# A delta-rule attention and mixture-of-experts kernel on eight cores: another form of the triangular inverses, of the moving averages and of the token lists, and other places for the first expert's weights

## What was changed

- Inverse: with F = A - I and X starting as I + A^T, each of six steps computes F' = X^T F (TensorE, copied by ScalarE) and X = 2X + F'^T X (TensorE, VectorE), in 14 steps numbered 0 to 13. The transposed squares are gone.
- Moving average: v is kept with channels on the partitions; VectorE runs the recurrence itself by a scan of 512 tokens for each half of the channels, with the last column of the unit before as its start. GpSimd rounds the result, and TensorE transposes it back per chunk; v is transposed too (`vt`). The convolution of v has 8 products of 512 columns in place of 32 of 128.
- One more PSUM bank is in the rotation (3 for 2). The place table has new numbers.
- Lists of experts 1 to 7: the one-hot is 128 wide, and which of the 4 blocks a token is in is put into the right-hand table.
- Expert 0's weights: no longer loaded during the output projection. They come as f32, w1 once the output projection's stores are done, w2 after the first gather, and are rounded by ScalarE (w1) and VectorE (w2). The loads of w1 pieces 4 and 5 stand behind the first gather.
- Start: the constants are loaded first; the first head's three weights come as f32 and are rounded on chip.
- The host lays all weights and the transposed input out so that each partition's part is contiguous. The scaling of the output weights moves from VectorE to GpSimd.

```diff
-    g.d["rot"] = Rot((6, 7))
+    g.d["rot"] = Rot((6, 7, 3))
...
+def pe_V(g, T, n, ct):
+    h, i = UNITS[n][0], 4 + ct
+    ps = g.PS[g.rot.take(T, ("V", n, ct), g.a_V, n, ct)]
+    T.wait_ge(g.v_P.sem, g.v_P.at(n, i))
+    for j in range(4):
+        mm = T.matmul(ps[:, 0:512], g.dg[h % 2][:, 512 * i + 128 * j:512 * i + 128 * (j + 1)],
+                      g.pre[:, 516 * i + j:516 * i + j + 512], start=(j == 0), stop=(j == 3))
...
+def pe_vt(g, T, n):
+
+    b = g.rot.take(T, ("vt", n), g.a_vt, n)
+    T.wait_ge(g.a_V.sem, g.a_V.at(n, 1))
+    for c in range(4):
+        for ct in range(2):
+            mm = T.transpose(g.PSb[b][:, 256 * c + 128 * ct:256 * c + 128 * (ct + 1)],
+                             g.vt[n % 2][:, 512 * ct + 128 * c:512 * ct + 128 * (c + 1)], g.c_identb[:, :])
...
-MT = (0, 512, 896, 1152, 1280)
...
+def dve_mt(g, V, n, k):
+
+
+    ct = k // 2
+    y, before = g.ys[n % 2], g.ys[(n - 1) % 2]
+    one = slice(512 * ct, 512 * (ct + 1))
+    if k % 2 == 0:
+        V.wait_ge(g.a_gb.sem, g.a_gb.at(n))
+        V.wait_ge(g.a_V.sem, g.a_V.at(n, ct))
+        if n > 0:
+            V.wait_ge(g.v_mt.sem, g.v_mt.at(n - 1, 3))
+        if n > 1:
+            V.wait_ge(g.p_ef.sem, g.p_ef.at(n - 2))
+        op = V.scalar_tensor_tensor(out=y[:, one], in0=g.gbs, scalar=1.0, in1=g.vt[n % 2][:, one], op0=ALU.subtract,
+                                    op1=ALU.mult)
     else:
-        P.wait_ge(g.v_mt.sem, g.v_mt.at(n - 1, 3))
-    for c in range(4):
-        op = P.tensor_tensor(out=g.d1[:, MT[c]:MT[c] + 128], in0=g.c_identb[:, :],
-                             in1=col(g, "go", n, 0)[:, c:c + 1].to_broadcast([128, 128]), op=ALU.mult)
-    op.then_inc(g.p_d1.sem, g.p_d1.up(n))
-
-
-def dve_mt(g, V, n, c):
-
-    if c == 0:
-        V.wait_ge(g.p_d1.sem, g.p_d1.at(n))
-        V.wait_ge(g.a_gb.sem, g.a_gb.at(n))
-        if n > 1:
-            V.wait_ge(g.pe_em.sem, g.pe_em.at(n - 2, 3))
-    if c < 4:
-        w = 512 - 128 * c
-        op = V.tensor_tensor_scan(out=g.mt[n % 2][:, MT[c]:MT[c] + w], data0=g.gbs[:, 128 * c:512],
-                                  data1=g.d1[:, MT[c]:MT[c] + w], initial=0.0, op0=ALU.mult, op1=ALU.add)
-    else:
-        op = V.tensor_tensor_scan(out=g.cp[n % 2][96:128, 0:512], data0=g.gbs[96:128, 0:512],
-                                  data1=g.zero[96:128, 0:512], initial=g.c_e127[96:128, 0:1], op0=ALU.mult, op1=ALU.add)
-    op.then_inc(g.v_mt.sem, g.v_mt.up(n, c))
+        V.wait_ge(g.v_mt.sem, g.v_mt.at(n, k - 1))
+        start = before[:, 512 * ct + 511:512 * ct + 512] if UNITS[n][1] > 0 else 0.0
+        op = V.tensor_tensor_scan(out=y[:, one], data0=g.gbs, data1=y[:, one], initial=start, op0=ALU.mult,
+                                  op1=ALU.subtract)
+    op.then_inc(g.v_mt.sem, g.v_mt.up(n, k))
+
+
+def pool_ef(g, P, n):
+
+    P.wait_ge(g.v_mt.sem, g.v_mt.at(n, 3))
+    if n > 1:
+        P.wait_ge(g.pe_em.sem, g.pe_em.at(n - 2, 3))
+    P.tensor_copy(out=g.efm[n % 2], in_=g.ys[n % 2]).then_inc(g.p_ef.sem, g.p_ef.up(n))
+
+
+LAST = 13
...
     if k == 1:
-        if n > 0:
-            T.wait_ge(g.a_t.sem, g.a_t.at(n - 1, 8))
         T.wait_ge(g.v_t.sem, g.v_t.at(n, 0))
         for c in range(4):
-            mm = T.transpose(g.PSb[4][:, 128 * c:128 * (c + 1)], g.pq[0][:, 256 * c:256 * c + 128], g.c_identb[:, :])
+            mm = T.transpose(g.PSb[2][:, 128 * c:128 * (c + 1)], g.pq[:, 128 * c:128 * (c + 1)], g.c_identb[:, :])
         mm.then_inc(g.pe_t.sem, g.pe_t.up(n, 1))
         return
-    pq, tt = g.pq[k % 2], g.tt[(k - 1) % 2]
-    p = [pq[:, 256 * c:256 * c + 128] for c in range(4)]
-    q = [pq[:, 256 * c + 128:256 * (c + 1)] for c in range(4)]
-    if k == 2:
-        T.wait_ge(g.v_t.sem, g.v_t.at(n, 1, "q"))
-    if k <= 7:
-        for s in range(2):
-            if k > 2:
-                T.wait_ge(g.a_t.sem, g.a_t.at(n, k - 1, s))
-            pb = g.PS[2 + s]
-            for i in range(2):
-                c = 2 * s + i
-                mm = T.matmul(pb[:, 256 * i:256 * i + 128], q[c], p[c], start=True, stop=True)
-                if k <= 6:
-                    mm = T.matmul(pb[:, 256 * i + 128:256 * (i + 1)], p[c], q[c], start=True, stop=True)
-            mm.then_inc(g.pe_t.sem, g.pe_t.up(n, k, s))
-    if k >= 3:
-        T.wait_ge(g.v_t.sem, g.v_t.at(n, k - 1 if k > 3 else 1))
-        if k == 8:
-            T.wait_ge(g.a_t.sem, g.a_t.at(n, 7, 1))
+    j, y = k // 2, g.tt[(k // 2 - 1) % 2]
+    if k % 2 == 0:
+        T.wait_ge(g.v_t.sem, g.v_t.at(n, k - 1))
         for c in range(4):
             o = slice(128 * c, 128 * (c + 1))
-            if k == 8:
-                T.matmul(g.PS[4][:, o], g.c_identb[:, :], tt[:, o], start=True, stop=False)
-            mm = T.matmul(g.PS[4][:, o], p[c], tt[:, o], start=(k < 8), stop=True)
-        mm.then_inc(g.pe_t.sem, g.pe_t.up(n, k, "t"))
+            mm = T.matmul(g.PS[2][:, o], y[:, o], g.pq[:, 512 + 128 * c:512 + 128 * (c + 1)], start=True, stop=True)
+        mm.then_inc(g.pe_t.sem, g.pe_t.up(n, k))
+        return
+    if k == LAST:
+        if n == 0:
+            T.wait_ge(g.v_id2.sem, g.v_id2.at())
+        T.matmul(g.PS[4][:, 0:512], g.id2, y, start=True, stop=False)
+    T.wait_ge(g.a_t.sem, g.a_t.at(n, k - 1))
+    for c in range(4):
+        o = slice(128 * c, 128 * (c + 1))
+        mm = T.matmul(g.PS[4][:, o], g.ff[:, o], y[:, o], start=(k < LAST), stop=(k < LAST or c == 3))
+    mm.then_inc(g.pe_t.sem, g.pe_t.up(n, k))
...
+    ident = g.c_identb[:, :].rearrange("p (j m) -> p j m", j=1).to_broadcast([128, 4, 128])
+    if k == 1:
+        V.wait_ge(g.v_t.sem, g.v_t.at(n, 0))
+        V.tensor_tensor(out=each(g.pq[:, 512:1024]), in0=each(g.pq[:, 0:512]), in1=ident, op=ALU.subtract)
         V.wait_ge(g.pe_t.sem, g.pe_t.at(n, 1))
-        q = each(g.pq[0], 256)[:, :, 128:256]
-        V.tensor_copy(out=q, in_=each(g.PSb[4][:, 0:512])).then_inc(g.v_t.sem, g.v_t.up(n, 1, "q"))
-        V.tensor_tensor(out=each(g.tt[0]), in0=each(g.PSb[4][:, 0:512]),
-                        in1=g.c_identb[:, :].rearrange("p (j m) -> p j m", j=1).to_broadcast([128, 4, 128]),
+        V.tensor_tensor(out=each(g.tt[0]), in0=each(g.PSb[2][:, 0:512]), in1=ident,
                         op=ALU.add).then_inc(g.v_t.sem, g.v_t.up(n, 1))
-    elif 3 <= k <= 7:
-        V.wait_ge(g.pe_t.sem, g.pe_t.at(n, k, "t"))
-        V.wait_ge(g.v_t.sem, g.v_t.at(n, k - 1 if k > 3 else 1))
-        V.tensor_tensor(out=g.tt[k % 2], in0=g.tt[(k - 1) % 2], in1=g.PS[4][:, 0:512],
-                        op=ALU.add).then_inc(g.v_t.sem, g.v_t.up(n, k))
+    elif k % 2 == 1 and k < LAST:
+        j = k // 2
+        V.wait_ge(g.pe_t.sem, g.pe_t.at(n, k))
+        V.wait_ge(g.v_t.sem, g.v_t.at(n, k - 2))
+        V.scalar_tensor_tensor(out=g.tt[j % 2], in0=g.tt[(j - 1) % 2], scalar=2.0, in1=g.PS[4][:, 0:512], op0=ALU.mult,
+                               op1=ALU.add).then_inc(g.v_t.sem, g.v_t.up(n, k))
...
+    if k > 1 and k % 2 == 0:
+        A.wait_ge(g.pe_t.sem, g.pe_t.at(n, k))
+        A.activation(out=g.ff, in_=g.PS[2][:, 0:512], func=AF.Copy).then_inc(g.a_t.sem, g.a_t.up(n, k))
...
-    carry = UNITS[n][1] > 0
-    for s in range(c + 1):
-        o = MT[s] + 128 * (c - s)
-        mm = T.matmul(ps[:, 0:256], g.mt[n % 2][:, o:o + 128], g.vt[n % 3][:, 256 * s:256 * (s + 1)], start=(s == 0),
-                      stop=(s == c and not carry))
-    if carry:
-        for i in range(2):
-            mm = T.matmul(ps[:, 0:256], g.cp[n % 2][96:128, 128 * c:128 * (c + 1)], g.ehl[96:128, 256 * i:256 * (i + 1)],
-                          start=False, stop=(i == 1))
+        T.wait_ge(g.p_ef.sem, g.p_ef.at(n))
+    for ct in range(2):
+        o = 512 * ct + 128 * c
+        mm = T.matmul(ps[:, 128 * ct:128 * (ct + 1)], g.efm[n % 2][:, o:o + 128], g.c_identb[:, :], start=True, stop=True)
     mm.then_inc(g.pe_em.sem, g.pe_em.up(n, c))
...
+    if e == 0:
+        for j in range(4):
+            mm = T.matmul(g.PS[7][:, 4 * j:4 * (j + 1)], g.oh[t % 8][:, 128 * j:128 * (j + 1)],
+                          g.c_R[:, 4 * (8 * t + e):4 * (8 * t + e) + 4], start=(t == 0 and j == 0), stop=(t == 15),
+                          skip_group_check=True)
+    else:
+        mm = T.matmul(g.PS[7][:, 0:16], g.ohb[t % 8], g.rr[:, 16 * (8 * t + e):16 * (8 * t + e) + 16],
+                      start=(t == 0), stop=(t == 15))
...
+def dve_split(g, V):
+
+    pos, lo = g.posm[:, 0:128], g.posm[:, 128:256]
+    ge = [g.ge[:, 128 * j:128 * (j + 1)] for j in range(4)]
+    for j in range(4):
+        op = V.tensor_scalar(out=ge[j], in0=pos, scalar1=128.0 * j, scalar2=None, op0=ALU.is_gt)
+    op.then_inc(g.v_rr.sem, g.v_rr.up("ge"))
+    V.wait_ge(g.v_rr.sem, g.v_rr.at("ge"))
+    for j in range(1, 4):
+        V.scalar_tensor_tensor(out=lo, in0=ge[j], scalar=-128.0, in1=pos if j == 1 else lo, op0=ALU.mult,
+                               op1=ALU.add).then_inc(g.v_rr.sem, g.v_rr.up("lo", j))
+        V.wait_ge(g.v_rr.sem, g.v_rr.at("lo", j))
```

(145 more changed lines are left out.)

368 lines of the change are left out of this document (170 added, 198 removed).

## The program it belongs to

```python
# per batch entry: x is [2048, 1024], 4 heads of 256
q, k, v = (silu(causal_conv4(x @ W.T)) for W in (Wq, Wk, Wv))
beta, gamma, mix = sigmoid(x @ Wb.T), sigmoid(x @ Wdec.T), sigmoid(x @ Wmix.T)
# delta rule in chunks (the kernel's chunks are 128 tokens long)
A = -tril(kb @ k.T, -1); T = inverse(I - A); u = T @ vc; w = T @ kbc
u_new = u - w @ S; o_d = q @ S + tril(q @ k.T) @ u_new; S = S + k.T @ u_new   # chunk after chunk
# moving average of v over all tokens
s = gamma * s + (1 - gamma) * v
o = rmsnorm((1 - mix) * o_d + mix * s); x1 = layernorm(x + o @ Wo.T)
# 8 experts, each takes its 512 best tokens
probs = softmax(x1 @ choice_w.T); G, I = top_k(probs.T, 512)
out = layernorm(x1 + scatter_add(G * (silu(x1[I] @ w1) @ w2)))
```

## Baseline

| stretch (us) | what runs there | TensorE busy | granted clock | DMA share |
|---|---|---|---|---|
| 0 to 30 | first loads, gates | 5.66 | 0.99 | 1.00 |
| 30 to 100 | first units | 57.88 | 0.84, then 0.96 | 1.05, then 0.50 |
| 100 to 500 | units at full pace | 371.01 | 0.98, then 1.00 | 0.75, then 0.64 |
| 500 to 600 | last units, output projection | 91.21 | 0.97, then 1.00 | 0.26, then 0.65 |
| 600 to 680 | output projection, routing | 30.18 | 0.83, then 0.50 | 1.02, then 1.07 |
| 680 to 740 | lists, gather, expert 0 | 39.84 | 0.76 | 0.58 |
| 740 to 1140 | experts | 386.89 | 1.00 | 1.05, then 0.95 |
| 1140 to 1208 | last expert, final norm | 44.28 | 0.85 | 0.79 |

### One profiled run, no edit

How to read it: one execution, slowest core, us unless ns; L and a number is a source line. 1 busy time by engine, 2 the same in 40 slices (tenths; PEclk the granted TensorE clock), 3 DMA queues, 4 the chain that set the end, 5 groups by cost and what they waited for, 6 DMA issues and landing times.

```text
span 1207.5 us, 23424 instructions; the slowest of 8 cores (1198.2 to 1207.5 us)
## 1 busy us (share of the span) xinstructions
PE 1027.0 (85%) x7432; PEld 573.9 (48%) x7559; DVE 541.1 (45%) x1202; ACT 532.3 (44%) x967; POOL 329.0 (27%) x493
## 2 busy tenths in 40 slices
PE   1888999799989999989960179999999999999992
PEld 0455565466656666655530144444444444444441
DVE  3256666766676666667645512212121212100173
ACT  1356666566666666658861032222222222222253
POOL 2012323533353333222230102313131313131035
PEclk9899999899999999999985579999999999999997
DMA  9965597965586555333799919998989898988595
GB/s 195 138 140 104 142 164 169 166 153 140 141 150 165 135 138 135 101 106 141 225 249 213 174 48 156 208 196 184 198 197 193 196 188 187 194 194 221 194 361 211
DMA packets 106468, 208.66 MB, mean 173 GB/s; under 512 B 8055, under 2 KB 56183, under 8 KB 106352
## 3 DMA queue, kind: packets, MB, share of 16 engines
q0 software_dynamic: 70608, 110.89, 54.9%
q1 hardware_dynamic: 35744, 96.27, 23.9%
HBM read 219.50 MB, written 67.11 MB: 237 GB/s over the span
## 4 chain that ended last, share of the span: by engine, by line
PE 73%; DMA 7%; DVE 6%; issue 6%; ACT 3%; POOL 2%; SPq 1%; DVEq 0%; POOLq 0%; ACTq 0%
PE ps L1367 16%; PE ps L1388 16%; PE ps L503 14%; PE ps L550 4%; PE ps L1036 3%; PE ps L587 2%; DMA AR<-accd 2%; PE ps L766 2%; PE ps L778 2%; DMA AR<-hs 2%; PE ps L859 2%; PE ps L768 1%; DMA AR<-x1s,idxc 1%; PE ps L863 1%; DVE AR L1235 1%
## 5 line engine op out<-in xcount | busy, mean ns | idle before, releaser
L1367 PE MATMUL ps<-AR 128*128 128x512 bf16 x993 | 230.8, 380 | 14.3 <-ACT AR L1459 11.5
L1388 PE MATMUL ps<-AR 128*128 128x512 bf16 x969 | 218.6, 380 | 1.2
L503 PE MATMUL ps<-AR 128*128 128x512 bf16 x724 | 174.2, 387 | 8.2 <-DVE gt L481 4.2
L1388 PEld LDWEIGHTS ps<-AR 128*128 128x128 bf16 x992 | 95.9, 98 | 111.6 <-issue 3.5
L1475 ACT ACTIVATE AR<-ps 128x512 bf16<-128x512 f32 x128 | 76.1, 597 | 159.1 <-PE ps L1367 159.1
L1367 PEld LDWEIGHTS ps<-AR 128*128 128x128 bf16 x1024 | 92.8, 97 | 111.7 <-issue 14.4
L1459 ACT ACTIVATE AR<-ps 128x1024 bf16<-128x1024 bf16 x32 | 32.4, 1025 | 242.3 <-PE ps L1315 242.3
L503 PEld LDWEIGHTS ps<-AR 128*128 128x128 bf16 x768 | 74.3, 100 | 83.0 <-issue 12.4
L821 ACT ACTIVATE AR<-ps 128x512 bf16<-128x512 f32 x160 | 86.7, 597 | 29.2 <-PE ps L768 29.2
L1425 DVE TENSOR_SCALAR AR<-ps,gcol 128x512 f32<-128x512 f32 x48 | 33.8, 747 | 144.9 <-PE ps L1388 144.9
L539 DVE CAST AR<-ps 128x512 bf16<-128x512 f32 x96 | 66.6, 693 | 57.0 <-PE ps L503 54.6
(11 more groups left out here) (183 smaller groups left out, 1640.9 us busy)
## 6 DMA issues: line engine op xcount, KB each, us to landing
AR<-w POOLq DMA_DIRECT2D x36, 1024.0 KB, 21.9
AR<-w POOLq DMA_DIRECT2D x56, 512.0 KB, 7.2
w<-AR SPq DMA_DIRECT2D x56, 512.0 KB, 3.4
AR<-w SPq DMA_DIRECT2D x28, 1024.0 KB, 16.8
AR<-hs SPq DMA_DIRECT2D x16, 512.0 KB, 6.1
accd<-AR SPq DMA_DIRECT2D x16, 512.0 KB, 4.1
AR<-accd SPq DMA_DIRECT2D x16, 512.0 KB, 12.1
x1s<-AR SPq DMA_DIRECT2D x16, 256.0 KB, 3.9
```

What stands on the lines that cost most here:

```text
L503: mm = T.matmul(ps[:, 0:512], w[:, kk, 128 * (i % 2):128 * (i % 2 + 1)], g.hs_fm[b][:, 512 * kk:512 * (kk + 1)], start=(kk == 0), stop=(kk ...
L1367: mm = T.matmul(ps[:, 0:512], w1[:, kk, 128 * (m % 4):128 * (m % 4 + 1)], xe[:, KTOP * kk:KTOP * (kk + 1)], start=(kk == 0), stop=(kk == 7))
L1388: mm = T.matmul(pss[nh][:, 0:512], g.h_fm[kk][:, 128 * tm:128 * (tm + 1)], w2[:, kk % 4, 512 * nh:512 * (nh + 1)], start=(kk == 0), stop=( ...
```

## Measured

The kernel now needs 6.4% less time.

The kernel takes 1130.37 us (median of 4 runs, 1129.18 to 1132.01) where it took 1207.45 us: a ratio of 0.9362, with a 95% interval of 0.9346 to 0.9378. That is 77 us less. In some executions of these kernels the cores of one die run at a lower granted clock and take longer; the times given here leave such executions out.

A forecast was written before the change was run, and what follows sets the result against it. TensorE was taken to set the pace in the units, with stages waiting for DMA in between. Savings of 40 + 7 + 8 + 7 + 4 less a 4 us stall gave 62 us, so 1145 us, between 1120 and 1172.

The forecast's parts named there:

- The units' term: In the 16 attention units, fewer TensorE products for the average, v and the inverse: 2.5 us a unit, 40 us less.
- The strongest way to the other side: Inverse's longer alternating chain no longer hides, 3 us more a unit; expert 0 stalls 20 us: 1217 us; slower had chance 0.05.
- The start: At the kernel's start, the 13.0 us load of the constants goes ahead of the inputs: 4 us less.
- The gather: The first gather, 16.2 us, falls to about 8: 8 us less.
- The output projection: Expert 0's weight loads leave this stage, and with them the 15.8 us wait for an input tile: 7 us less.
- The lists: For 7 experts, each list step of four products becomes one product, 0.06 us less, 16 times each: 7 us less.
- The stall of expert 0: Expert 0's w2, starting only behind the gather beside four megabytes of w1, stalls its products: 4 us more.

## Review

### Why the prediction was right, and where its terms were not

The forecast was 1145 us between 1120 and 1172; the kernel took 1130.37 us, 77 us less than before where 62 were summed up.

**The main cause.** 49 of the 77 us come from the 16 units of the attention, each of which takes 28.18 us where it took 31.47. The change made three things at once there: fewer TensorE products (the new inverse and the new moving average), a new order of the steps on every engine, and a third PSUM bank in the rotation (a bank holds TensorE's result until another engine has copied it out). The new forms gain nothing without the new order. In the kernel before, the new inverse alone made it 73 us slower and the new average alone 11 us. With both, the third bank and all the rest of the change in place, but the steps in the old order, the kernel took 1222.67 us, 15 us more than the kernel before; with two banks on top 1260.02 us. The new order is thus worth 92 us to the new forms: about 81 in the units, 8 before the first k q product of unit 0 and 5 between the last unit's k q products and the end of the output projection.

The smaller work explains the smaller part, at about half its price: 2.1 us a unit put back into the finished kernel cost 1.05 us a unit, and 0.96 us a unit taken from the old kernel gave 0.58. Even with the 2.1 us put back a unit takes 2.2 us less than before. Two things stay open. No run gave the old forms a new order or a third bank, so what these would have gained alone is not known. And the old order holds the new steps at one choice of places only, and the bank's 37 us were measured in that order.

The share of 300 us in which TensorE is busy, times the length of a unit, tells the same (means over the eight cores, 150 to 450 us):

| kernel | a unit, us | busy | idle |
|---|---|---|---|
| before | 31.47 | 29.5 | 1.9 |
| after | 28.18 | 26.3 | 1.9 |
| after, 2.1 us of products put back | 29.23 | 28.2 | 1.0 |
| before, 0.96 us of products left out (mean) | 30.89 | 28.9 | 2.0 |
| before with the new inverse alone | 35.64 | 29.4 | 6.2 |
| before with the new average alone | 31.97 | 28.4 | 3.6 |
| after in the old order | 33.56 | 28.1 | 5.4 |
| the same with two banks | 35.62 | 28.1 | 7.6 |

The kernels "after" and "after in the old order" do the same products, and yet the busy time is 1.8 us a unit different. Busy time holds the end of each product that nothing follows at once: in the kernel before with the new inverse alone, four products of 128 columns take 0.38 us where they stand alone (L768), and the convolution of v counts 219 ns for a single product and 61 ns each in its runs of 32 (25.5 us over 416). So an order that leaves fewer gaps can lower busy time as well as idle time. That this makes up the whole 1.8 us was not shown. These are two windows, 150 to 450 us, of the slowest core of the kernel after and of the kernel after in the old order (length, then busy time of PE, PEld, DVE, ACT and POOL, granted clock, DMA share, GB/s); both lack some forty records of PE:

```profile
150.00:450.00 300.00, 274.14 (x2198) 169.89 (x2239) 194.13 (x390) 194.31 (x411) 124.60 (x166) 0.98 0.78 166
```

```profile
150.00:450.00 300.00, 249.68 (x1895) 143.16 (x1929) 169.81 (x335) 172.26 (x359) 107.86 (x144) 0.99 0.75 145
```

The Trainium skill, page "TensorE: Matmul & The Clock Gate", Part 1, gives about 56 ns between such products at the full clock. The trace agrees: on the chain of the kernel before a run of 32 (L587) takes 1.79 us, 56 ns each.

**The units' term, 40 us: near in size, wrong in its reason.** The prediction counted the removed products at their price in TensorE time, 3.0 us a unit trimmed to 2.5, and took that as saved, since TensorE was 93% busy. In the two runs that changed the work alone, only about half of its price was saved or paid. It also set the new inverse's twelve alternating hops aside (products that each wait for a copy or a sum on another engine), "three units are in work", as if they hid by themselves. They do not: in the old kernel with the new inverse alone TensorE waits 30.5 of 300 us for the copies and sums between them and 10.2 more for the first X, and the kernel takes 1279.5 us. In the finished kernel these waits are gone. That is the work of the place table, since in the old order they are 31.8 us with three banks and 28.9 with two. The third bank takes away another wait, 14.9 us of the convolutions for the copy of the transposed v. The two errors went opposite ways, and that the sum came out near is luck in this term. The strongest way to the other side named the right danger, a chain that no longer hides. By its own numbers (48 us more in the units, 20 for expert 0, the other 26 us still gained) it should read 1249 us and not 1217. The finished kernel in the old order came out at 1222.67 us, with units 2.1 us longer than before.

**The start, 4 us: it gave 16.5.** The first k q product of unit 0 comes at 43.0 us instead of 59.5. The prediction took the 13 us for the constants as mostly hidden. In the kernel before they held up the diagonals on VectorE (7.3 us for two heads), then the first gates and convolutions, and TensorE took up its products again at a granted clock of 0.50 (30 to 34.5 us). With the order of the loads and of VectorE's first work put back, the otherwise finished kernel took 1155.09 us, 24 more, of which 21.6 are there at unit 0 and never come back; there five loads stand ahead of the constants, not the three of before. But the loads are not all of it. With the new loads and the steps of the units in the old order the first k q product came at 50.9 us. So some 9 of the 16.5 us are there with the old order of steps, and the other 8 came only with the new one. This is the largest mis-sized term.

**The gather, 8 us: it gave 14.** The transfer of the first gather, on the chain, fell from 16.20 to 4.33 us. The prediction put this down to expert 0's weights leaving the stretch. With them loaded early again, but from contiguous rows, the gather stretch was 14.10 us, as in the kernel after, not the 28.30 us of before. So the new place of the loads is not what it needs. What remains is the layout: the same ten loads land in 19.1 us instead of 40.6 and are over before the gather. No run had the old layout with the new places, so this is by exclusion.

**The output projection, 7 us: it gave about 3** (+1.4 at its last product, -4.6 at the search). The 15.81 us wait for an input tile left the chain, but the projection's last product did not come sooner; why is not shown. The new place does matter once the rows are contiguous: with the loads put back the projection's end came 17.7 us later and the search another 4.4 us, 1147.77 us in all, because input tiles then took 26.8 us to land, where they took 11.3 in the kernel before.

**The lists, 7 us: right.** Old lists in the new kernel took 1139.48 us, 9 more; the stretch of the experts was 5.75 us longer.

**The stall of expert 0, 4 us: right,** 3.6 us, with 1.8 more between the first gathered rows and its first product. Its way was not foreseen. TensorE does not wait for w2 itself, but for the one-hots of a later expert, which stand on VectorE behind the rounding of a late piece of w2.

### What to carry to other kernels

An engine that is 93% busy in a kernel whose engines run in a fixed order does not turn removed work into time one to one; here it was about a half. Measure that rate first, by putting some harmless work in or leaving some out, before summing up savings. A new form with more hops between engines must be judged together with its order and its buffers: here each new form alone in the old order made the kernel slower, by 73 and 11 us, and together in the new order they made it faster. Try the new order on the old form too; that run is missing here. At the start, load what the first consumer needs first: small constants behind 5 MB of inputs took 32 us to land.

### What the runs showed of the hardware

- Constants of some 360 KB took 32.34 us to land when they were issued on SyncE's queue behind five loads of 1 MB each, and 13.02 us behind three. GpSimd's loads ran beside them in both. In the kernel after, issued ahead of those loads, they took 4.2 us.
- In expert 0 of the kernel after, after a wait of 3.31 us for a one-hot, 8 products of 512 columns took 3.57 us where the ones before took 1.89, at a granted clock of 0.50 (651.0 to 655.4 us). From 580 to 610 us the granted clock was 0.50 too, which is 1.2 GHz, in a stretch in which TensorE was busy 4.26 of 30 us. At the start, after a wait of 18.1 us, 8 such products also took 3.57 us, and the next 16 took 4.14; the profile shows no lower clock there, so that this is the same cause is inferred. The Trainium skill, page "TensorE: Matmul & The Clock Gate", Part 1, gives 1.2 GHz as what the array has by default and says that activity lifts it to 2.4. The trace agrees.
- The same ten loads of expert 0's weights, 1 MB each when cast by the DMA from 2 MB of f32, landed in 40.6 us from rows of 2 KB and 4 KB, and in 19.1 us from contiguous rows (medians), while other loads ran beside them. The other traffic paid: an input tile of 512 KB issued beside them took 26.8 us instead of 11.3. Contiguous rows do not ensure a short landing: beside the f32 loads of the kernel after, three such loads took 36.5 us.
- Loads without the cast can stand on SyncE's queue, as expert 0's pieces now do. The Trainium skill, page "DMA: Bandwidth & Descriptors", section "Rules for kernel authors", has casts issued from GpSimd. In these kernels all casting loads are on GpSimd's queue, and no run shows another way.
